# Attention: every row-maximum tile runs one quad ahead, and the second half's shift rows are turned at job 3 and sent before the next loads

## The chip, the cores and the metric

One core of a Trainium2 chip runs one program that holds a whole two-layer network. The metric is the device time of one execution in microseconds (us). Names used below: PE is TensorE (matmuls and transposes; PEld its weight loads), ACT is ScalarE, DVE is VectorE, POOL is GpSimd, SP is the engine that here does nothing but issue transfers, in program order. Every engine takes its own instructions in order and waits on semaphores.

## The reference

The program is a state-space layer, a feed-forward layer on selected tokens, an attention layer and a mixture of experts. The change is in the attention alone, which is

```
att = einsum('bhqd,bhkd->bhqk', q, k) / sqrt(32)      # 2 sequences, 16 heads, 1024 x 1024
att = where(causal, -1e9, att)
att = softmax(att, axis=-1)
out = einsum('bhqk,bhkd->bhqd', att, v)
```

The softmax takes the largest score of each query row away before the exponential. That largest score is the "shift" of the row.

## The kernel before, in words

The function `attend` works in eight **quads**, numbered 0 to 7 here: four heads at a time (group `c`) of one of two sequences (`b`), in the order (0,0), (0,1), (1,0), (1,1) and so on. Queries, keys and the other operands of a quad lie in one of two buffers; while quad n is worked on, the next one is prepared in the other buffer.

The main work of a quad is 48 **jobs**, k = 0 to 47. A job is one score matmul of one head (`score`, L1435: a block of 128 keys against up to 512 queries, plus a small matmul that adds the causal mask on the diagonal, L1438) and one exponential on ACT (L1514). Jobs 0 to 15 belong to the first half of the queries and get narrower (512, 384, 256, 128 columns, four jobs each); jobs 16 to 47 belong to the second half. After every second job PE also does `weigh` (L1453), which multiplies the exponentials of the four heads of the step before with the values, or with ones for the row sums. Scores alternate between two PSUM buffers, so score k waits for exponential k - 2.

The shifts are found beforehand from **tiles**: 48 per quad (`tile`, L1415, on PE; `largest`, L1538 and L1540, on DVE), the first 16 for the first half of the queries, the other 32 for the second. Tiles run on two other PSUM buffers that also serve the **turning** of the shifts: DVE negates the maxima (`make_shift`, L1549 to L1556), PE transposes them (`turn_rows`, L1425), ACT copies them to SBUF (`read_rows`, L1501), and SP sends them with four small transfers into two extra rows of the query operand (`place_rows`, L1342), where the score matmul adds them up against rows of ones in the key operand. Job 0 needs the first half's rows, job 16 the second half's (`shift_in`).

In the kernel before, 42 tiles of the next quad (`AHEAD`) are spread over jobs 7 to 47 of a quad, by the widths of the jobs; the last 6 tiles of a quad (`TAIL`) run beside its own jobs 0 to 5, and the second half's shifts are turned at its own job 6. The order is written out by hand on every engine.

On SP, a quad first waits until all scores of the quad before are done, then issues 24 loads of the next quad's queries and keys (`load`, L1331: six of 128 KB for each head, head 0 first) and one of the values (`load_v`, L1335), then the second half's shift rows of the quad at hand, then the store of the quad before (L1347), then the first half's shift rows of the next quad. A tile's first use of a head waits for that head's six loads (`qk_in`, checked on PE in `tile`). POOL meanwhile fills a scratch tensor of another layer with zeros, three transfers of 512 KB each time DVE has normalised a half quad (`normalise`; L1389).

Of the kernel before, what the change touches and what calls it, by code (L numbers as in the profile page):

```python
# [24 lines left out]
Z = 1  # L25
# [1218 lines left out]
def attend(nc, a, late_weights):  # L1244
# [7 lines left out]
    TILES = [(h, t, 0) for h in range(HG) for t in range(TT)]  # L1252
    TILES += [(h, t, part) for h in range(HG) for t in range(TT, NQT) for part in range(2)]
    N_LOW = HG * TT
    TAIL = 6
    ROW_JOBS = (N_LOW, len(TILES) + 1)
    K_ROWS = 3 * HD
    K_ALL = K_ROWS + 2
# [3 lines left out]
    with Scope(nc, "att") as s:  # L1262
# [22 lines left out]
        ps_o = s.ps("ps_o", [P, NO, CH])  # L1285
        ps_l = s.ps("ps_l", [P, NO, CH])

        consts, small_ok, cast_ok, z_ok, w_in = (s.sem(n) for n in ("consts", "small_ok", "cast_ok", "z_ok", "w_in"))
        s_full, exp_ok, a_full, top_ok, topm_ok, first_ok, shift_ok, r_full, rows_ok = (s.sem(n) for n in (
            "s_full", "exp_ok", "a_full", "top_ok", "topm_ok", "first_ok", "shift_ok", "r_full", "rows_ok"))  # L1290
        pv_ok, turned_ok, inv_ok, rec_ok, norm_ok = (s.sem(n) for n in ("pv_ok", "turned_ok", "inv_ok", "rec_ok", "norm_ok"))
# [17 lines left out]
            quad(NHG - 1, 1, (NHG - 1, 0), None)  # L1309


        AHEAD = len(TILES) - TAIL
        width = [CH - span(k // HG)[0] for k in range(JOBS)]
        upto = lambda k: AHEAD * sum(width[TAIL + 1:k + 1]) // sum(width[TAIL + 1:])

        def tiles_ahead(k):

            return range(upto(k - 1), upto(k)) if k > TAIL else range(0)

        def ring(j):  # L1320

# [2 lines left out]
        @block.sync  # L1324
        def _(sp):
            def load(c, b):
                part = slice(b * L, (b + 1) * L)
                for h in range(HG):
                    for dst, name, parts in ((q, "s_q", (0, 0, 1)), (kT, "s_k", (0, 1, 0))):
                        for n, which in enumerate(parts):  # L1330
                            sp.dma_start(dst[n * HD:(n + 1) * HD, b, h, :],  # L1331
                                         a[name][bass.ds(c, 1), which, h * HD:(h + 1) * HD, part].rearrange("g d t -> (g d) t")).then_inc(qk_in[b][h], 16)

            def load_v(c, b):
                sp.dma_start(v_rows[:, b, :, :], a["s_v"][b * L:(b + 1) * L, bass.ds(c * P, P)].rearrange(  # L1335
                    "(t p) n -> p t n", p=P)).then_inc(v_in[b], 16)

            def place_rows(c, b, half):

                s.hold(sp, rows_ok, Z + (c * B + b) * NCH + half + 1)  # L1340
                for h in range(HG):
                    sp.dma_start(q[K_ROWS:K_ALL, b, h, half * CH:(half + 1) * CH],  # L1342
                                 shift_rows[2 * h:2 * h + 2, b, half, :]).then_inc(shift_in[b][half], 16)

            def store(c, b):
                s.hold(sp, norm_ok, Z + NO + (c * B + b + 1) * NCH)
                sp.dma_start(a["s_o"].rearrange("(r x) d -> r (x d)", x=T // D)[bass.ds(c * P, P), b * L:(b + 1) * L],  # L1347
                             oT[:, b, :]).then_inc(o_out[b], 16)

            def quad(c, b, before, after):  # L1350
                g = c * B + b
                if after:

                    s.hold(sp, s_full, Z + g * JOBS)
                    load(*after)

                    s.hold(sp, pv_ok, Z + g * len(STEPS) * 2)
                    load_v(*after)
                else:
                    for w, name in late_weights:  # L1360
                        sp.dma_start(w[:, :, :], a[name].rearrange("(k p) n -> p k n", p=P)).then_inc(w_in, 16)
                place_rows(c, b, 1)
                if before:
                    store(*before)
                if after:
                    place_rows(*after, 0)

            sp.dma_start(mask[:, :], a["c_mask"][:, L - CH:L]).then_inc(consts, 16)
            sp.dma_start(ident[:, :], a["c_ident"]).then_inc(consts, 16)
            load(0, 0)  # L1370
            load_v(0, 0)
            place_rows(0, 0, 0)
            over_quads(sp, quad)
            store(NHG - 1, 1)
            for b in range(B):
                sp.wait_ge(o_out[b], Z + NHG * 16)
            sp.wait_ge(w_in, Z + len(late_weights) * 16)

        @block.gpsimd
        def _(pool):  # L1380
            nc.gpsimd.memset(zeros[:, :, :], 0.0).then_inc(z_ok, 1)
            pool.wait_ge(z_ok, Z + 1)
            N_Z = N_TILES * SLOT_TILE // Z_ROWS
            PER = N_Z // (NHG * B * NCH - 1) + 1
            with pool.Fori(0, N_Z // PER) as i:

                s.hold(pool, norm_ok, Z + NO + i + 1)
                for n in range(PER):
                    nc.gpsimd.dma_start(rows(a["s_xs"], (i * PER + n) * Z_ROWS, Z_ROWS), zeros[:, :, :]).then_inc(z_out, 16)  # L1389
            for n in range(N_Z // PER * PER, N_Z):  # L1390
                nc.gpsimd.dma_start(rows(a["s_xs"], n * Z_ROWS, Z_ROWS), zeros[:, :, :]).then_inc(z_out, 16)
            pool.wait_ge(z_out, N_Z * 16)

        @block.tensor
        def _(pe):
            def ring_free(g, r):

                if r >= 2 and r - 2 not in ROW_JOBS:
                    j = r - 2 - (r - 2 > N_LOW)
                    pe.wait_ge(top_ok, Z + g * len(TILES) + j + 1)  # L1400
                elif r >= 2:
                    pe.wait_ge(rows_ok, Z + g * NCH + 1)
                elif r == 0:
                    pe.wait_ge(top_ok, Z + g * len(TILES))
                else:
                    pe.wait_ge(rows_ok, Z + g * NCH)

# [47 lines left out]
                last.then_inc(pv_ok, 1)  # L1455

            pe.wait_ge(consts, Z + 32)
            for j in range(AHEAD):
                if j == N_LOW:
                    turn_rows(0, 0, 0)  # L1460
                tile(0, 0, j)
            pe.wait_ge(cast_ok, Z + 2)
            pe.wait_ge(small_ok, Z + 4)

            def quad(c, b, before, after):
                for k in range(JOBS):
                    step, h = k // HG, k % HG
                    if k == 0:
                        pe.wait_ge(shift_in[b][0], Z + (c + 1) * HG * 16)
                    if k == TT * HG:  # L1470
                        pe.wait_ge(shift_in[b][1], Z + (c + 1) * HG * 16)
                    score(c, b, k)
                    if k < TAIL:
                        tile(c, b, AHEAD + k)
                    if k == TAIL:
                        turn_rows(c, b, 1)
                    if after:
                        for j in tiles_ahead(k):
                            if j == N_LOW:
                                turn_rows(*after, 0)  # L1480
                            tile(*after, j)
                    last = (c, b, step - 1) if step else before and (*before, len(STEPS) - 1)
                    if last and h % 2:
                        weigh(*last, h == 3)
# [6 lines left out]
        def _(act):  # L1491
# [13 lines left out]
            def quad(c, b, before, after):  # L1505
                g = c * B + b
                for k in range(JOBS):
                    step, h = k // HG, k % HG
                    lo, hi = span(step)
                    act.wait_ge(s_full, Z + g * JOBS + k + 1)  # L1510

                    if h == 0:
                        act.wait_ge(pv_ok, Z + (g * len(STEPS) + step - 1) * 2 if step or before else Z)
                    nc.scalar.activation(p[:, step % 2, h, lo:hi], ps_s[:, k % NS, lo:hi], ACT.Exp, scale=SCALE).then_inc(exp_ok, 1)  # L1514
                    if k == TAIL:
                        read_rows(c, b, 1)
                    if after and N_LOW in tiles_ahead(k):
                        read_rows(*after, 0)
# [4 lines left out]
        def _(dve):  # L1523
            nc.vector.nop().then_inc(norm_ok, NO)
            nc.vector.nop().then_inc(r_full, NCH)
            nc.vector.memset(ones[:, :], 1.0).then_inc(small_ok, 1)
            nc.vector.memset(kT[K_ROWS:K_ALL, :, :, :], 1.0).then_inc(small_ok, 3)
            dve.wait_ge(consts, Z + 32)

            def largest(c, b, j):  # L1530
# [12 lines left out]
            def make_shift(c, b, half):  # L1543

                g = c * B + b
                dve.wait_ge(top_ok, Z + g * len(TILES) + (len(TILES) if half else N_LOW))
                top = top0
                if half:
                    nc.vector.tensor_tensor(topm[:, :, :], top1[:, :, :, 0], top1[:, :, :, 1], ALU.max).then_inc(topm_ok, 1)  # L1549
# [19 lines left out]
                dve.wait_ge(o_out[b], Z + c * 16)  # L1569
                nc.vector.tensor_tensor(oT[:, b, half * CH:(half + 1) * CH], ps_o[:, half, :], rec[:, :], ALU.mult).then_inc(norm_ok, 1)  # L1570

            for j in range(AHEAD):
                if j == N_LOW:
                    make_shift(0, 0, 0)
                largest(0, 0, j)

            def quad(c, b, before, after):
                for k in range(JOBS):
                    if k < TAIL:
                        largest(c, b, AHEAD + k)  # L1580
                    if k == TAIL:
                        make_shift(c, b, 1)
                        if before:
                            normalise(*before, 1)
                    if after:
                        for j in tiles_ahead(k):
                            if j == N_LOW:
# [944 lines left out]
```

## Time and profile before

| what | us |
|---|---|
| median of three runs (3165.99 to 3179.08) | 3166.08 |
| the profiled execution, its own time | 3171.81 |
| its span, first to last instruction | 3170.1 |
| busy over the span: PE, DVE, ACT, POOL | 2358.0, 1866.3, 990.8, 964.2 |

Times of single instructions below are us from the start of the span. The attention jobs run from 1985 to 2458, the tiles of quad 0 ahead of them from 1949. The granted clock is the share of TensorE's full 2.4 GHz that the chip gave it: 1.00 or, at 1.2 GHz, 0.50. An idle time in square brackets is how long the engine stood still before an instruction, with what it waited for behind the arrow.

### The profile page before, as it was taken

Reading aid. Unit: us, or ns where it says so; the run is one execution under the profiler, and the core shown is the slowest. Engines: PE = TensorE matmul, PEld = TensorE weight load, DVE = VectorE, ACT = ScalarE, POOL = GpSimd, SP = SyncE. Lnnn points to the kernel's source line nnn. Section 1 sums busy time; section 2 is a strip of 40 time slices with the busy share of each in tenths; the row PEclk is TensorE's granted clock in tenths of the full one; section 3 lists DMA queues with packets and bytes.
Section 4 is the critical chain, followed back from the end, with each engine's and each line's share of the span. In section 5 each row is a group of like instructions: output and inputs, shape, how many; then the busy total and the mean of one; then the engine's idle time right before and its main releaser. Section 6 shows DMA issues by size and latency. Waiting matters only on the chain. (4 is left out here: it accounts for less than half of the span.)

```text
span 3170.1 us, 33390 instructions
## 1 busy us (share of the span) xinstructions
PE 2358.0 (74%) x9729; PEld 1353.9 (43%) x9729; DVE 1866.3 (59%) x2342; ACT 990.8 (31%) x1419; POOL 964.2 (30%) x549
## 2 busy tenths in 40 slices
PE   7999566666666676582699496889889589249992
PEld 3444222222222222272555374333343477249992
DVE  4777599999999999866000444544554531324443
ACT  3545233323323323221210210333344121036661
POOL 1111276666666666402100200000000021234345
PEclk9999889989989999896799797977899789679996
DMA  3443567666567576256300455332241621368876
GB/s 137 157 153 144 191 226 217 192 209 224 162 215 215 165 231 216 92 210 227 111 27 10 178 200 179 103 113 95 93 133 61 244 83 41 117 225 278 282 269 246
DMA packets 245269, 528.80 MB, mean 167 GB/s; under 512 B 22724, under 2 KB 77140, under 8 KB 244532
## 3 DMA queue, kind: packets, MB, share of 16 engines
q1 hardware_dynamic: 233028, 486.23, 46.0%
q0 software_dynamic: 12144, 41.43, 3.5%
q8 instruction: 43, 0.70, 0.1%
q14 instruction: 54, 0.44, 0.0%
HBM read 367.75 MB, written 159.57 MB: 166 GB/s over the span
## 5 line engine op out<-in xcount | busy, mean ns | idle before, releaser
L596 POOL TENSOR_TENSOR scan_inp<-scan_du,scan_b_bc 128x1024 f32<-128x1024 f32 x256 | 601.3, 2353 | 373.8 <-DVE scan_h L611 308.0
L611 DVE TENSOR_TENSOR_SCAN scan_h<-scan_decay,scan_inp 128x1024 f32<-128x1024 f32 x256 | 582.1, 2278 | 36.3 <-POOL scan_inp L596 35.9
L673 PE MATMUL scan_ps_y<-scan_hc,scan_ident 128*128 128x512 f32 x1024 | 514.0, 626 | 75.8 <-DVE scan_y L623 75.8
L582 ACT ACTIVATE scan_decay<-scan_delta,scan_a_cur 128x1024 f32<-128x1024 f32 x256 | 286.1, 1118 | 639.9 <-DVE scan_h L611 639.9
L655 PE MATMUL scan_ps_c<-scan_cs,scan_sel 96*128 96x512 bf16 x512 | 161.2, 398 | 269.1 <-DVE scan_hc L635 236.5
L635 DVE TENSOR_TENSOR scan_hc<-scan_h,scan_ps_c 128x1024 f32<-128x1024 f32 x256 | 306.1, 1196 | 46.8 <-PE scan_ps_c L655 46.8
L673 PEld LDWEIGHTS scan_ps_y<-scan_hc,scan_ident 128*128 128x128 f32 x1024 | 203.4, 200 | 256.8 <-issue 137.4
L1514 ACT ACTIVATE att_p<-att_ps_s 128x512 f32<-128x512 f32 (+3 forms) x384 | 177.6, 489 | 299.6 <-PE att_ps_s L1438 155.6
L655 PEld LDWEIGHTS scan_ps_c<-scan_cs,scan_sel 96*128 96x128 bf16 x512 | 34.4, 100 | 477.9 <-DVE scan_hc L635 421.5
L1415 PE MATMUL att_ps_a<-att_kT,att_q 96*128 96x512 f32 (+3 forms) x384 | 169.9, 466 | 53.0 <-DVE att_top L1540 17.1
L1540 DVE CUSTOM_DVE_ANT_0 att_junk<-att_ps_a,att_mask 128x128 f32<-128x128 f32 (+3 forms) x256 | 123.4, 488 | 145.1 <-PE att_ps_a L1415 142.8
L2321 DVE TENSOR_TENSOR moe_wgu_lo<-moe_wgu,moe_wgu_hi 128x1024 fp32r<-128x1024 f32 x62 | 73.2, 1222 | 208.6 <-ACT moe_wgu_hi L2246 208.6
L1435 PE MATMUL att_ps_s<-att_q,att_kT 98*128 98x512 f32 (+3 forms) x384 | 164.4, 450 | 23.0 <-DMA att_q<-att_shift_rows 22.9
L1435 PEld LDWEIGHTS att_ps_s<-att_q,att_kT 98*128 98x128 f32 x384 | 79.9, 210 | 162.2 <-ACT att_p L1514 78.1
L273 PE MATMUL proj_ps_a<-proj_xnT,proj_w_in 128*128 128x512 f32 x320 | 142.8, 606 | 2.8 <-ACT proj_z L371 2.1
L273 PE MATMUL proj_ps_v<-proj_xnT,proj_w_in 128*128 128x512 f32 x288 | 129.2, 598 | 9.7 <-DVE proj_c_res L432 9.7
L2305 POOL TENSOR_TENSOR moe_wd_lo<-moe_wd,moe_wd_hi 128x1024 fp32r<-128x1024 f32 x31 | 74.5, 2404 | 198.1 <-ACT moe_wd_hi L2267 198.1
L1538 DVE TENSOR_REDUCE att_top<-att_ps_a 128x1 f32<-128x512 f32 x128 | 88.5, 691 | 75.4 <-PE att_ps_a L1415 66.9
L1389 POOL DMA_DIRECT2D s_xs<-att_zeros x30 | 21.7, 735 | 351.3 <-DVE att_oT L1570 351.3
L1415 PEld LDWEIGHTS att_ps_a<-att_kT,att_q 96*128 96x128 f32 x384 | 88.4, 234 | 90.0 <-DVE att_top L1540 34.4
L1041 DVE TENSOR_TENSOR ffn_y<-ffn_ps_y,ffn_b 128x512 f32<-128x512 f32 x8 | 5.5, 692 | 199.7 <-PE ffn_ps_y L1008 199.7
L1008 PE MATMUL ffn_ps_y<-ffn_w,ffn_hT 128*128 128x512 f32 x256 | 110.4, 593 | 1.6 <-ACT ffn_hT L1026 1.6
(298 smaller groups left out, 4501.9 us busy)
## 6 DMA issues: line engine op xcount, KB each, us to landing
scan_b_bc<-s_b SPq DMA_DIRECT2D x256, 512.0 KB, 10.4
s_xs<-att_zeros POOLq DMA_DIRECT2D x31, 512.0 KB, 4.7
moe_xs<-s_xs SPq DMA_DIRECT2D x31, 512.0 KB, 5.6
moe_wgu<-in_wg SPq DMA_DIRECT2D x31, 512.0 KB, 3.9
moe_wgu<-in_wu SPq DMA_DIRECT2D x31, 512.0 KB, 4.7
moe_wd<-in_wd SPq DMA_DIRECT2D x31, 512.0 KB, 5.3
s_ys<-moe_y SPq DMA_DIRECT2D x31, 512.0 KB, 5.9
scan_cs<-s_c SPq DMA_DIRECT2D x48, 256.0 KB, 15.5
```

Of the source, the lines that this page charges most:

```text
L273: last = nc.tensor.matmul(dst, w_in[:, k, m * P:(m + 1) * P], xnT[:, ch, k, :], start=(k == 0), stop=(k == KD - 1))
L582: nc.scalar.activation(decay[:, n % RD, :], delta[:, b, :], ACT.Exp, scale=a_cur[:, b, n:n + 1]).then_inc(exp_ok, 1)
L596: nc.gpsimd.tensor_tensor(inp[:, n % R, :], du[:, b, :], b_bc[:, k, :], ALU.mult).then_inc(inp_ok, 1)
L611: nc.vector.tensor_tensor_scan(h[:, n % NH_, :], decay[:, n % RD, :], inp[:, n % R, :], 0.0, ALU.mult, ALU.add).then_inc(scan_ok, 1)
L635: nc.vector.tensor_tensor(hc[:, n % R, :], h[:, n % NH_, :], ps_c[:, :], ALU.mult).then_inc(hc_ok, 1)
L655: last = nc.tensor.matmul(ps_c[:, half * 512:half * 512 + 512], sel[:, n % 4, :], cs[:, b, n // 4, half * 512:half * 512 + 512], start=Tru ...
L673: last = nc.tensor.matmul(ps_y[:, half * 512:half * 512 + 512], ident[:, :], hc[:, n % R, half * 512:half * 512 + 512], start=(n == 0), st ...
L1008: last = nc.tensor.matmul(ps_y[:, t % NV, :], hT[:, f, t * P:(t + 1) * P], w2[:, f, :], start=(f == 0), stop=(f == KF - 1))
L1415: nc.tensor.matmul(ps_a[:, ring(j) % NA, 0:n], q[0:K_ROWS, b, h, t * P:(t + 1) * P].bitcast(F32R), kT[0:K_ROWS, b, h, k:k + n].bitcast(F32 ...
L1435: last = nc.tensor.matmul(ps_s[:, k % NS, lo:hi], kT[:, b, h, kb * P:(kb + 1) * P].bitcast(F32R), q[:, b, h, half * CH + lo:half * CH + hi ...
L1514: nc.scalar.activation(p[:, step % 2, h, lo:hi], ps_s[:, k % NS, lo:hi], ACT.Exp, scale=SCALE).then_inc(exp_ok, 1)
L1540: nc.vector.tensor_tensor_reduce(junk[:, j % NA, 0:n], src, mask[:, CH - n:CH], 1.0, -HIGH, ALU.add, ALU.max, dst).then_inc(top_ok, 1)
```

## The change

All 48 tiles of a quad now run in the quad before, over jobs 7 to 45 (`FROM`, `TO`), and those of quad 0 ahead of its first job. Jobs 0 to 6 carry no tiles. The second half's shifts are made by DVE at the head of the quad and turned by PE at k = 2 (`TURN_AT`), and SP's quad begins with sending them, ahead of the loads of the next quad. The rows of ones are set by POOL instead of DVE, under a semaphore of their own, and the count of `top_ok` starts 128 higher.

```diff
-    TAIL = 6
+    TURN_AT = 2
+    FROM, TO = 7, 46
+    TOP_0 = Z + 8 * 16
...
-        AHEAD = len(TILES) - TAIL
         width = [CH - span(k // HG)[0] for k in range(JOBS)]
-        upto = lambda k: AHEAD * sum(width[TAIL + 1:k + 1]) // sum(width[TAIL + 1:])
+        upto = lambda k: len(TILES) * sum(width[FROM:k + 1]) // sum(width[FROM:TO])
         def tiles_ahead(k):
-            return range(upto(k - 1), upto(k)) if k > TAIL else range(0)
+            return range(upto(k - 1), upto(k)) if FROM <= k < TO else range(0)
...
             def quad(c, b, before, after):       # SP
                 g = c * B + b
+                place_rows(c, b, 1)
                 if after:
                     s.hold(sp, s_full, Z + g * JOBS)
...
-                place_rows(c, b, 1)
                 if before:
                     store(*before)
...
+            nc.gpsimd.memset(kT[K_ROWS:K_ALL, :, :, :], 1.0).then_inc(rows_of_ones_ok, 1)
...
-            for j in range(AHEAD):               # PE, ahead of quad 0
+            for j in range(len(TILES)):
...
                     score(c, b, k)
-                    if k < TAIL:
-                        tile(c, b, AHEAD + k)
-                    if k == TAIL:
+                    if k == TURN_AT:
                         turn_rows(c, b, 1)
...
-                    if k == TAIL:                # ACT
+                    if k == TURN_AT:
                         read_rows(c, b, 1)
...
-            nc.vector.memset(kT[K_ROWS:K_ALL, :, :, :], 1.0).then_inc(small_ok, 3)
...
             def quad(c, b, before, after):       # DVE
+                make_shift(c, b, 1)
                 for k in range(JOBS):
-                    if k < TAIL:
-                        largest(c, b, AHEAD + k)
-                    if k == TAIL:
-                        make_shift(c, b, 1)
-                        if before:
-                            normalise(*before, 1)
+                    if k == FROM - 1 and before:
+                        normalise(*before, 1)
```

SP, in the loop that does quads 1 to 6, from the last load of queries and keys on, before (`att_q<-s_q` and `att_kT<-s_k` are loads, `att_q<-att_shift_rows` is `place_rows`, L99 is a wait that the scope's `hold` makes):

```order
L1331 DMA att_q<-s_q 32x1024
L1331 DMA att_kT<-s_k 32x1024 x3
L99 ISA
L1335 ISA
L1335 DMA att_v_rows<-s_v 128x8x128
L99 ISA
L1342 DMA att_q<-att_shift_rows 2x512 x4
L1347 ISA
L1347 DMA s_o<-att_oT 128x1024
```

And now, from the head of the loop on (the change adds lines, so `load` is L1333 and `place_rows` L1344):

```order
L1309 ISA
L1344 DMA att_q<-att_shift_rows 2x512 x4
L99 ISA
L1333 ISA
L1333 DMA att_q<-s_q 32x1024 x2
L1333 ISA
L1333 DMA att_q<-s_q 32x1024
L1333 DMA att_kT<-s_k 32x1024 x3
```

The four transfers of the second half's shift rows stood behind all 24 loads and the values, and now stand ahead of the first load.

PE, jobs 5 to 7 in the same loop, before (`att_ps_s` is a score, `att_ps_a` with `att_kT` a tile, with `att_ident` the turning, `att_ps_o` and `att_ps_l` are `weigh`):

```order
L1435 MATMUL att_ps_s<-att_q,att_kT 128x384
L1438 MATMUL att_ps_s<-att_ident_b,att_mask_b 128x128
L1400 REGISTER_ALU
L1415 MATMUL att_ps_a<-att_kT,att_q 128x512
L1446 ISA
L1448 ISA
L1453 MATMUL att_ps_o<-att_p,att_v_rows 32x512 x4
...
L1425 MATMUL att_ps_a<-att_ident,att_shift 8x128 x4
...
L1415 MATMUL att_ps_a<-att_kT,att_q 128x128
```

And now, jobs 2, 3 and 7 (`score` is L1439, `tile` L1419, `turn_rows` L1429, `weigh` L1457):

```order
L1439 MATMUL att_ps_s<-att_q,att_kT 128x512
L1442 MATMUL att_ps_s<-att_ident_b,att_mask_b 128x128
L1404 REGISTER_ALU
L1427 ISA
L1429 MATMUL att_ps_a<-att_ident,att_shift 8x128 x4
...
L1457 MATMUL att_ps_l<-att_p,att_ones 32x128 x4
...
L1415 ISA
L1408 ISA
L1419 MATMUL att_ps_a<-att_kT,att_q 128x128
L1457 MATMUL att_ps_l<-att_p,att_ones 32x512 x4
```

The turning moved from job 6 to job 2, the tiles of the quad's own last six are gone from jobs 0 to 5, and the first tile of the next quad (128x128, with its wait for that quad's head 0) still stands at job 7, ahead of `weigh`.

## Rows read from the trace of the kernel before

**Rows 1.** Stretches, quads 0, 1, 3, 5: us, busy of five engines, clock, DMA share, GB/s.

```profile
1985.31:2040.36 55.05, 50.38 (x314) 22.62 (x313) 30.37 (x92) 23.29 (x50) 2.25 (x3) 0.93 0.08 30
2040.36:2105.25 64.89, 56.31 (x332) 24.88 (x329) 31.59 (x93) 23.43 (x50) 4.32 (x6) 0.82 0.36 115
...
2168.18:2236.37 68.19, 61.72 (x333) 26.50 (x329) 31.77 (x93) 23.72 (x50) 4.32 (x6) 0.75 0.34 109
...
2300.61:2357.56 56.95, 50.67 (x332) 22.42 (x328) 31.72 (x93) 23.10 (x50) 2.87 (x4) 0.94 0.36 112
```

**Rows 2.** Who waited for whom, 1945 to 2460: total, times, longest (us).

```profile
PE att_ps_s L1435 <- DMA att_q<-att_shift_rows: 22.9, 5, 6.6
```

**Rows 3.** Timeline of SP's issues in quad 2, from 2105.25: start, us.

```profile
2104.89 1.31 SPq L1331 DMA_DIRECT2D att_q<-s_q  x3
...
2118.47 3.80 SPq L1342 DMA_DIRECT2D att_q<-att_shift_rows  x4
...
2142.34 2.44 SPq L1342 DMA_DIRECT2D att_q<-att_shift_rows  x4
```

**Rows 4.** Stretches of 2 us in quad 2, columns as in rows 1.

```profile
2107.00:2109.00 2.00, 2.00 (x17) 1.11 (x18) 1.41 (x5) 1.24 (x3) 0.00 (x0) 1.00 0.80 240
...
2117.00:2119.00 2.00, 2.00 (x25) 1.12 (x24) 0.82 (x3) 1.02 (x4) 0.00 (x0) 1.00 1.05 408
...
2125.00:2127.00 2.00, 1.16 (x3) 1.04 (x4) 0.00 (x0) 0.24 (x1) 0.00 (x0) 0.50 0.13 50
```

**Rows 5.** Timeline of PE in quad 2: turning, first tile of quad 3, job 16.

```profile
2111.59 0.60 PE L1425 MATMUL att_ps_a<-att_ident,att_shift 128*8 128x128 f32 x4 [0.27 <-DVE att_shift L1556]
...
2112.25 0.31 PE L1415 MATMUL att_ps_a<-att_kT,att_q 96*128 96x128 f32 x1
...
2125.84 0.79 PE L1435 MATMUL att_ps_s<-att_q,att_kT 98*128 98x512 f32 x1 [6.58 <-DMA att_q<-att_shift_rows]
```

**Rows 6.** Stretches from job 16 to job 28 of quads 0, 1, 3, 6.

```profile
2001.79:2018.86 17.07, 13.63 (x85) 5.95 (x81) 11.40 (x37) 7.34 (x13) 2.25 (x3) 1.00 0.25 94
2060.24:2083.77 23.53, 22.03 (x81) 9.40 (x81) 11.40 (x37) 7.69 (x13) 2.16 (x3) 0.53 0.19 70
...
2187.97:2212.55 24.58, 23.08 (x82) 9.48 (x82) 11.44 (x37) 7.69 (x13) 2.16 (x3) 0.50 0.21 79
...
2374.14:2395.03 20.89, 18.71 (x81) 7.90 (x81) 11.49 (x37) 7.46 (x13) 0.00 (x0) 0.67 0.05 12
```

**Rows 7.** Timeline of ACT in quad 2: first exponentials, copy of the turned rows.

```profile
2105.97 1.09 ACT L1514 ACTIVATE att_p<-att_ps_s 128x512 f32<-128x512 f32 x2 [1.01 <-PE att_ps_s L1438]
...
2112.22 0.57 ACT L1501 COPY att_shift_rows<-att_ps_a 8x512 f32<-8x512 f32 x1 [0.38 <-PE att_ps_a L1425]
```

**Rows 8.** Timeline of the first loads of quad 0 and its first tiles.

```profile
1943.48 1.35 SPq L1331 DMA_DIRECT2D att_q<-s_q  x3
...
1949.37 0.77 PE L1415 MATMUL att_ps_a<-att_kT,att_q 96*128 96x128 f32 x2 [16.02 <-DMA att_kT<-s_k]
...
1951.99 1.14 PE L1415 MATMUL att_ps_a<-att_kT,att_q 96*128 96x384 f32 x2 [1.85 <-DVE att_top L1540]
```

**Rows 9.** Stretches from job 16 to job 47: quad 5, quad 7 (no tiles).

```profile
2319.02:2356.53 37.51, 33.11 (x210) 14.17 (x206) 22.46 (x65) 15.46 (x31) 0.00 (x0) 1.00 0.10 39
2429.62:2453.49 23.87, 23.77 (x170) 8.46 (x166) 2.37 (x4) 14.39 (x30) 0.00 (x0) 1.00 0.01 1
```

**Rows 10.** Timeline of POOL in quad 2, and sizes of transfers, KB each, us to landing.

```profile
2114.79 2.16 POOL L1389 DMA_DIRECT2D s_xs<-att_zeros  x3 [43.86 <-DVE att_oT L1570]
...
s_xs<-att_zeros POOLq DMA_DIRECT2D x31, 512.0 KB, 4.7
att_q<-s_q SPq DMA_DIRECT2D x96, 128.0 KB, 3.1
```

**Rows 11.** Timeline of PE: pairs of tiles ahead of quad 0.

```profile
1981.15 1.11 PE L1415 MATMUL att_ps_a<-att_kT,att_q 96*128 96x512 f32 x2 [0.68 <-DVE att_top L1538]
1982.84 1.26 PE L1415 MATMUL att_ps_a<-att_kT,att_q 96*128 96x512 f32 x2 [0.57 <-DVE att_top L1538]
```

More of the change, by code:

```diff
@@ L1286, in attend @@
         ps_l = s.ps("ps_l", [P, NO, CH])
-        consts, small_ok, cast_ok, z_ok, w_in = (s.sem(n) for n in ("consts", "small_ok", "cast_ok", "z_ok", "w_in"))
+        consts, small_ok, rows_of_ones_ok, cast_ok, z_ok, w_in = (s.sem(n) for n in (
+            "consts", "small_ok", "rows_of_ones_ok", "cast_ok", "z_ok", "w_in"))
         s_full, exp_ok, a_full, top_ok, topm_ok, first_ok, shift_ok, r_full, rows_ok = (s.sem(n) for n in (
@@ L1380, in _ @@
         def _(pool):
+            nc.gpsimd.memset(kT[K_ROWS:K_ALL, :, :, :], 1.0).then_inc(rows_of_ones_ok, 1)
+            pool.wait_ge(rows_of_ones_ok, Z + 1)
             nc.gpsimd.memset(zeros[:, :, :], 0.0).then_inc(z_ok, 1)
@@ L1399, in ring_free @@
                     j = r - 2 - (r - 2 > N_LOW)
-                    pe.wait_ge(top_ok, Z + g * len(TILES) + j + 1)
+                    pe.wait_ge(top_ok, TOP_0 + g * len(TILES) + j + 1)
                 elif r >= 2:
@@ L1403, in ring_free @@
                 elif r == 0:
-                    pe.wait_ge(top_ok, Z + g * len(TILES))
+                    pe.wait_ge(top_ok, TOP_0 + g * len(TILES))
                 else:
@@ L1462, in _ @@
             pe.wait_ge(cast_ok, Z + 2)
-            pe.wait_ge(small_ok, Z + 4)
+            pe.wait_ge(small_ok, Z + 1)
+            pe.wait_ge(rows_of_ones_ok, Z + 1)
             def quad(c, b, before, after):
@@ L1525, in _ @@
             nc.vector.nop().then_inc(r_full, NCH)
+            for n in range(8):
+                nc.vector.nop().then_inc(top_ok, 16)
             nc.vector.memset(ones[:, :], 1.0).then_inc(small_ok, 1)
-            nc.vector.memset(kT[K_ROWS:K_ALL, :, :, :], 1.0).then_inc(small_ok, 3)
             dve.wait_ge(consts, Z + 32)
@@ L1545, in make_shift @@
                 g = c * B + b
-                dve.wait_ge(top_ok, Z + g * len(TILES) + (len(TILES) if half else N_LOW))
+                dve.wait_ge(top_ok, TOP_0 + g * len(TILES) + (len(TILES) if half else N_LOW))
                 top = top0
@@ L1570, in normalise @@
                 nc.vector.tensor_tensor(oT[:, b, half * CH:(half + 1) * CH], ps_o[:, half, :], rec[:, :], ALU.mult).then_inc(norm_ok, 1)
-            for j in range(AHEAD):
+            for j in range(len(TILES)):
                 if j == N_LOW:
```

## The prediction

> **What bounds the kernel now.** The page's chain of waits reaches only into the program's last stage, so I went stage by stage: first who waited for whom within the attention, then the attention cut at job 0 of each quad, then single timelines of one quad. The reader is to see three things.
>
> First, quads that do the same work take different times [rows 1]: 55.05 us (quad 0) and 56.95 (quad 5) against 64.89 and 68.19 (quads 1 and 3; quads 2, 4 and 6 lie between these). PE, which takes all its work in order, is the engine that sets them: between job 0 and job 48 it is busy for 50 to 62 us of them, DVE for about 31, ACT for about 23.
>
> Second, part of the difference is a wait: five times, in quads 1, 2, 3, 4 and 6, PE stands before job 16 for the second half's shift rows, 22.9 us in all, 6.6 at most [rows 2]. Quad 2 shows why. SP starts the loads at 2104.89 and reaches the rows' transfers at 2118.47 [rows 3]; the DMA engines work at 0.80 to 1.05 of their capacity until the queue is drained at about 2125 [rows 4]; job 16 starts at 2125.84, after 6.58 us [rows 5]. The rows are tiny (8 x 512 numbers) but land with the last of some 5 MB.
>
> Third, the rest of the difference is TensorE's clock. Quads 0 and 5 had a granted clock of 0.93 and 0.94, quads 1 and 3 of 0.82 and 0.75 [rows 1], and the same twelve jobs, 16 to 28, took 17.07 us at 1.00 but 23.53, 24.58 and 20.89 at 0.53, 0.50 and 0.67 [rows 6], just behind those waits. A wait of PE so costs 3.8 to 7.5 us more than itself; I take 5.7, the middle, since of the two quads not shown one lies near each end.
>
> **What is removed.** The rows are now sent before the loads, when the DMA engines have nothing else, and ten jobs earlier than they are needed. The five waits go: -22.9 us. If nothing takes their place, so do the five slow stretches behind them: 5 x 5.7 = -28.5.
>
> **What takes its place: the first tile of the next quad.** SP is one queue, and the loads now stand behind rows that do not exist when the quad begins. When do the loads start? Count from job 0. ACT begins the first exponential at +0.7 and does two in 1.1 [rows 7]; the third score needs the first exponential done (two buffers), at +1.3, so its own exponential runs from about +2.0 to +2.6. PE's transposes (0.6 us [rows 5]) behind the third score are done by then, and ACT's copy adds 0.57 [rows 7]: the rows exist at +3.2. SP issues them in 2.44 us when the queue is free [rows 3]; the first load starts at about +5.85. Before, it started at -0.36 (2104.89 against job 0 at 2105.25).
>
> When does head 0 land? In an idle queue, at the very start of the attention, PE could begin its first tile 5.89 us after the first load's issue (1943.48 to 1949.37 [rows 8]). So head 0 is there at +11.7 (5.85 + 5.89); before it was at about +5.5, in time for the first tile of the next quad at +7.0 (2112.25 [rows 5]).
>
> When does PE want it? The tile still stands at job 7, but six tiles ahead of it are gone. From job 16 to job 47 quad 5 does 37 tiles and quad 7 none, so a tile costs PE (37.51 - 23.87) / 37 = 0.369 us where PE is the limit [rows 9], so six cost at most 2.2; at least 0, if the exponentials set the pace of jobs 0 to 6. I take 1.4, nearer the first, because ACT in quad 2 still idles 1.01 us before its first exponentials and 0.38 before the copy [rows 7]. PE so reaches the tile at +5.6 and stands **6.1 us** (bounds 4.7 and 6.9) in each of the seven quads that have a successor, quads 0 and 5 included, which do not wait today: 7 x 6.1 = +42.7. Behind the tile stand `weigh` and score 8, so everything waits. In quad 0 the loads lose most: they went out while its own tiles still ran ahead of job 0, and now wait for its job 2.
>
> The clock was low behind the waits of today [rows 1, 6], so I give each of the seven the same 5.7: +39.9. (The bounds are 0, if the clock holds, and 7.5.) The Trainium skill, "TensorE: Matmul & The Clock Gate", section "Part 1: The HAM clock gate", has the throttled state as the default and activity as what releases it; by that rule the place of a wait does not matter, only that PE stands, and the sum keeps the 39.9, where a reading that ties the slow clock to the wide jobs 16 to 28 would drop it.
>
> **The zero fills.** In quads 1 to 5 POOL's three fills of 512 KB follow the normalising of the quad before: they began at 2114.79, 9.5 us after job 0 and behind most loads [rows 10]. DVE's normalising no longer stands behind the turning at job 6 and needs only `weigh` at job 3, so I put them three jobs, some 3 us, sooner, at about +6, together with head 0's six loads of 128 KB. Alone the loads move at 240 GB/s, with the fills all together 408 [rows 4]. If both share evenly, head 0's 0.79 MB takes 3.9 us and not 3.3, 0.6 more; if the fills went first, 1.57 MB / 408 = 3.9 more; if the loads are through in time, 0. I take 1.0, near the even share: 5 x 1.0 = +5.0 (0 to 19.5). The Trainium skill, "DMA: Bandwidth & Descriptors", section "Queues, rings and completion order", says that a DMA engine takes turns between the queues with work, a packet at a time; by that the price would be the 0.6, and the sum 2 us lower.
>
> **Moved tiles.** The own last six tiles leave jobs 0 to 6: -1.4 in each of eight quads, -11.2. Seven quads take six more of their successor's into jobs 7 to 45, mostly at PE's limit: 7 x 6 x 0.369 = +15.5. Quad 0's last six run ahead of its first job, where a pair takes 1.69 us (1981.15 to 1982.84 [rows 11]): +5.1. The rows of ones leave DVE, behind which PE stood 1.85 us once [rows 8]; the next heads' loads were only just there, so between 0 and -1.9, and I take -0.5. On POOL they lie under the first tiles, and the first score is some 36 us away (1949.37 to 1985.31 [rows 1, 8]). The late weights now go out behind quad 7's rows; the 23.87 us from its job 16 to its job 47 alone [rows 9] cover the four of them, and nothing in the attention uses them.
>
> **The sum.** -22.9 - 28.5 + 42.7 + 39.9 + 5.0 - 11.2 + 15.5 + 5.1 - 0.5 = +45.1. Against the profiled execution's own 3171.8 that gives 3216.9; it was 5.7 above the median of the runs, so I forecast 3166.1 + 45.1 = **3211 us**, slower by 1.4%. A difference of 0.5% (16 us) is about what can be told from no change.
>
> **The rivals.**
> - *The clock does not fall behind a wait at job 7.* For it: narrow jobs follow, not the wide ones of [rows 6]. Against it: each stretch shown behind a wait was slow. Then the 39.9 is gone: +5.2, 3171 us. 13%. The rule of the Trainium skill on the clock gate, above, speaks against it too.
> - *No wait at job 7: faster.* The mechanism is head 0 landing by +5.6. It needs loads that start at -0.3 as before, or a PE that comes 6 us later; SP's order speaks against it, and for it only that I could have the pace of jobs 0 to 6 wrong. It decides for the change where the wait and its slow clock together fall below (42.7 + 39.9 - 45.1) / 7 = 5.4 us a quad, so at under 5.4 with a good clock. With none: 45.1 - 42.7 - 39.9 - 5.0 = -42.5, 3124 us. 10%.
> - *The fills go ahead of the loads.* 19.5 instead of 5.0: +59.6, 3226 us. For it: the longest wait on the rows, 6.58 us [rows 5], was in a quad with fills. Against it: the loads are issued first. 7%.
> - The forecast itself: 70%. Its own range, waits of 4.7 to 6.9 and a slow clock of 3.8 to 7.5, is 3188 to 3229.
>
> The range of 8 in 10 leaves out the faster rival and the top end: 3166 to 3230. Faster by over 0.5%: 10%. Within 0.5%: 14%, the good-clock rival and an edge of the forecast. Slower: 76%.
>
> **What the profile after would show.** The wait on the shift rows gone from job 16; in its place seven waits of the tile line on the loads of `att_q` or `att_kT`, at job 7, of about 6 us; SP's four row transfers at +3.3 of each quad and the first load near +5.9; quads 0 and 5 at 65 us or more; slow clock from about job 7 into job 20. The forecast is wrong if PE does not stand at job 7, stands there for under 4 us, or if the clock stays at 1.00 across the wait.

## The result, and the profile after

The changed kernel takes 3236.02 us (median of four runs, 3231.93 to 3239.14) against 3170.76 for the kernel before on the same chip: a ratio of 1.0202, 95% interval 1.0173 to 1.0231. It is slower by 65 us where 45 were forecast, and 6 us above the top of the range; 4.7 us of the distance to the 3211 are the kernel before itself, from whose 3166.1 the forecast started. The profiled execution took 3237.15 us.

The new wait stands where the forecast put it. This row is from the view of who waited for whom in the changed kernel, over the attention's jobs (total, times, longest); the row of [rows 2], the wait for the shift rows, has no successor in it:

```profile
PE att_ps_a L1419 <- DMA att_kT<-s_k: 51.3, 7, 9.0
```

Seven waits of the first tile of the next quad for head 0, one in each quad that has a successor. The timeline of quad 2, which begins at 2128.47, shows how one comes about (start, us; compare [rows 3, 5, 7, 10]):

```profile
2130.93 0.56 ACT L1504 COPY att_shift_rows<-att_ps_a 8x512 f32<-8x512 f32 x1
...
2131.58 2.38 SPq L1344 DMA_DIRECT2D att_q<-att_shift_rows  x4
...
2134.33 1.32 SPq L1333 DMA_DIRECT2D att_q<-s_q  x3
2134.89 2.16 POOL L1393 DMA_DIRECT2D s_xs<-att_zeros  x3 [40.34 <-DVE att_oT L1574]
...
2142.33 0.47 PE L1419 MATMUL att_ps_a<-att_kT,att_q 96*128 96x128 f32 x1 [8.04 <-DMA att_kT<-s_k]
```

The copied rows exist 3.0 us into the quad, SP sends them at +3.1, the first load goes out at +5.86, the zero fills at +6.4, and head 0 lands at +13.9 after PE has stood 8.04 us. The quads as a whole, cut at job 0 as in [rows 1] (length, busy of five engines, granted clock, DMA share, GB/s; quads 0, 1, 3 and 5):

```profile
1987.82:2055.34 67.52, 58.51 (x314) 25.07 (x313) 30.92 (x95) 23.88 (x50) 2.24 (x3) 0.80 0.28 79
2055.34:2128.47 73.13, 59.90 (x332) 26.51 (x329) 31.58 (x94) 23.57 (x50) 4.31 (x6) 0.79 0.31 102
...
2200.41:2270.19 69.78, 55.76 (x332) 23.89 (x329) 32.00 (x96) 23.35 (x50) 4.31 (x6) 0.85 0.34 106
...
2343.38:2413.41 70.03, 55.83 (x332) 23.88 (x329) 31.85 (x96) 23.35 (x50) 2.87 (x4) 0.85 0.29 91
```

Quads 0 and 5, which did not wait before, have become 12.5 and 13.1 us longer; quad 1 8.2, quad 3 1.6. In quads 0 and 5 that is more than their new waits of 3.5 and 8.4 us: inside a quad, some work has become slower too. (In quads 1 and 3 a wait of 9.0 and 7.8 us replaces one of 5.9 and 2.5, and quad 3 ran at a clock of only 0.75 before.) Which part, the runs below tell.

### The profile page after: what moved, and what is told of

The parts are those of the page before. It is cut to its first block and busy times, and to the rows that moved or that the text cites. A ratio compares the mean times of both kernels' runs of the same rounds, so it can differ in the third digit from the quotient of the medians.

```text
span 3235.4 us, 33567 instructions
## 1 busy us (share of the span) xinstructions
PE 2385.3 (74%) x9729; PEld 1365.0 (42%) x9729; DVE 1859.0 (57%) x2341; ACT 991.3 (31%) x1419; POOL 970.1 (30%) x550
## 5 line engine op out<-in xcount | busy, mean ns | idle before, releaser
L611 DVE TENSOR_TENSOR_SCAN scan_h<-scan_decay,scan_inp 128x1024 f32<-128x1024 f32 x256 | 582.1, 2279 | 36.5 <-POOL scan_inp L596 36.1
L1419 PE MATMUL att_ps_a<-att_kT,att_q 96*128 96x512 f32 (+3 forms) x384 | 169.6, 479 | 111.2 <-DMA att_kT<-s_k 68.4
L1439 PE MATMUL att_ps_s<-att_q,att_kT 98*128 98x512 f32 (+3 forms) x384 | 167.9, 458 | 1.4
L1419 PEld LDWEIGHTS att_ps_a<-att_kT,att_q 96*128 96x128 f32 x384 | 88.4, 237 | 160.3 <-issue 66.0
L1439 PEld LDWEIGHTS att_ps_s<-att_q,att_kT 98*128 98x128 f32 x384 | 83.0, 219 | 151.3 <-issue 83.9
```

The source lines that it names most:

```text
L611: nc.vector.tensor_tensor_scan(h[:, n % NH_, :], decay[:, n % RD, :], inp[:, n % R, :], 0.0, ALU.mult, ALU.add).then_inc(scan_ok, 1)
L1419: nc.tensor.matmul(ps_a[:, ring(j) % NA, 0:n], q[0:K_ROWS, b, h, t * P:(t + 1) * P].bitcast(F32R), kT[0:K_ROWS, b, h, k:k + n].bitcast(F32 ...
L1439: last = nc.tensor.matmul(ps_s[:, k % NS, lo:hi], kT[:, b, h, kb * P:(kb + 1) * P].bitcast(F32R), q[:, b, h, half * CH + lo:half * CH + hi ...
```

## The experiments

Each kernel ran beside the kernel before on the same chip; the ratio is to that. The kernel before took 3169 to 3172 us there, so a difference of two experiments is good to some 3 us. Theory A is the forecast's own (SP's order makes head 0 late, and waits cost slow clock), B and C put the loss elsewhere.

**1. The rows behind the loads again, all else as changed.**

```diff
             def quad(c, b, before, after):       # SP
-                place_rows(c, b, 1)
...                                               # the loads, the values
+                place_rows(c, b, 1)
                 if before:
                     store(*before)
```

> The changed kernel with one thing undone: SP sends the second half's shift rows behind the loads again; tiles, turning at job 3 and all else stay. Theory A (SP's order is what costs: the loads come too late for the first tile at job 7): the wait of 8 us before the first tile is gone, the wait for the rows at job 16 is back at 5 to 8 us in quads 1 to 6, and what remains above the kernel before is the moved tiles alone, 10 to 25 us: 3180 to 3196. Theory B (48 tiles in 39 jobs crowd PE, DVE and the two PSUM buffers, and that is most of the loss): the time stays above 3215.

Measured: 3202.31 us, ratio 1.0107 (1.0082 to 1.0132). Between the two theories: PE no longer waits at job 7 and waits at job 16 again, in six quads:

```profile
PE att_ps_s L1439 <- DMA att_q<-att_shift_rows: 38.9, 6, 7.6
```

So the loss divides: 3169.1 (the kernel before, beside it) to 3202.3, **33 us, comes with the moved tiles** and all that moved with them (the turning, the normalising and with it the zero fills, the rows of ones), and 3202.3 to 3236.0, **34 us, with sending the rows ahead of the loads**. The second agrees with the forecast in its sum (-22.9 - 28.5 + 42.7 + 39.9 + 5.0 = +36.2) but not in its parts: from this kernel to the changed one the waits on transfers grew by 51.3 - 38.9 = 12.4 us, where the forecast had 42.7 + 5.0 - 22.9 = 24.8. The first was forecast at a quarter (-11.2 + 15.5 + 5.1 - 0.5 = +8.9). Part of the 33 is that the wait at job 16 itself grew from 22.9 to 38.9 us: without tiles in jobs 0 to 6 PE reaches job 16 about 1.2 us sooner, and quad 5, which had not waited, now does.

**2. Matmuls in the wait, to keep TensorE busy.** 24, and in a second run 38, matmuls whose result nobody reads, in quads 1 to 6.

```diff
+                        if k == FROM and before:
+                            ring_free((c * B + b) + 1, 0)
+                            for n in range(24):          # 38 in the second
+                                nc.tensor.matmul(ps_a[:, 0, :], q[0:K_ROWS, b, 0, 0:P].bitcast(F32R),
+                                                 kT[0:K_ROWS, b, 0, 0:CH].bitcast(F32R), start=True, stop=True)
                         for j in tiles_ahead(k):
```

> The changed kernel with 24 matmuls of 512 columns in front of the first tile at job 7 of quads 1 to 6, into a PSUM buffer that is free then; they compute nothing that is used and take about 6 us at full clock, so they lie inside the wait of 8 us that PE has there. Nothing else changes. Theory A (the wait also lowers TensorE's clock, and that costs 8 to 10 us in each of the six quads): the clock stays at 1.00 behind job 7 and the kernel gets faster by 35 to 60 us, 3176 to 3200. Theory B (the slow stretches behind job 7 come from crowded tiles and not from the clock): no change, 3230 to 3240.

Measured: 3232.60 us, ratio 1.0204 (1.0178 to 1.0229), no change. It does not decide: 24 matmuls left waits of 3.0 to 3.9 us in five quads. Only in quad 6 did they fill the wait, and the quad fell from 69.66 to 62.36 us.

> As the run with 24 idle-filling matmuls, but 38 of them: 24 took 5.6 us and left 3.0 to 3.9 us of waiting in quads 1 to 5, in which the clock still fell; only quad 6, where they filled the wait, got faster (69.66 to 62.36 us). Theory A (a wait before job 7's tile costs about 6 us of slow clock on top): no wait of over 1 us is left before the first tile, quads 1 to 5 lose the slow clock behind it, and the kernel gets faster than the changed one by 25 to 45 us. Theory B (the clock falls in any case at jobs 20 to 24, where PE waits 2 us for DVE's normalising, so what is won at job 8 is lost there): under 12 us.

Measured: 3222.16 us, ratio 1.0165 (1.0138 to 1.0192), 14 us less than the changed kernel (12 by the ratios), so close to theory B's limit and far from A. Quad 4 shows one reason; the stretches are jobs 8 to 16 and jobs 20 to 24 (columns as above), first of the changed kernel, then with the 38 matmuls:

```profile
2287.31:2297.78 10.47, 10.47 (x57) 5.00 (x53) 2.43 (x10) 2.62 (x8) 0.00 (x0) 0.50 0.86 236
2303.70:2314.16 10.46, 8.65 (x36) 3.61 (x32) 6.62 (x20) 2.96 (x5) 2.15 (x3) 0.61 0.40 151
```

```profile
2278.89:2284.78 5.89, 5.89 (x57) 3.07 (x53) 2.22 (x9) 2.34 (x8) 0.00 (x0) 1.00 1.00 265
...
2288.97:2300.82 11.85, 9.48 (x35) 3.40 (x31) 6.94 (x20) 2.96 (x5) 2.16 (x3) 0.62 0.37 139
```

Kept busy, TensorE does jobs 8 to 16 at full clock, 4.6 us faster. But in jobs 20 to 24 the clock is low in both. In the changed kernel it has been low here since job 7; with the 38 matmuls it falls at job 21, after PE has stood 2.09 us while DVE normalises the first half. The wait at job 7 is so not alone in lowering it.

The time does not show all that the matmuls won, for they brought a loss of their own. This wait is not in the changed kernel:

```profile
PE att_ps_s L1439 <- issue: 6.8, 2, 4.0
```

PE stands ahead of job 0 of quads 3 and 5, where the loop starts its next round, for nothing that the profile shows (`issue`), and jobs 0 to 6 behind it ran at a clock of 0.50, in 8.71 us each instead of 6.33 and 6.12: 11.8 us in all. Over quads 1 to 6, jobs 8 to 20 became 27 us shorter, 4.5 a quad, and jobs 20 to 28 took 101 us in both kernels, so theory B's loss there did not come in the sum. By these stretches the slow clock behind job 7 cost near the lower end of theory A; the time of the whole kernel does not decide.

**3. The zero fills away from the loads.** POOL sends six after each first half instead of three after each half.

```diff
-            PER = N_Z // (NHG * B * NCH - 1) + 1
+            PER = 2 * (N_Z // (NHG * B * NCH - 1) + 1)
-                s.hold(pool, norm_ok, Z + NO + i + 1)
+                s.hold(pool, norm_ok, Z + NO + i * 2 + 1)
```

> The changed kernel with POOL's zero fills moved: six after the first half of quads 0 to 4 is normalised, and none beside the loads at the head of a quad. Theory A (the fills share the DMA engines with head 0's loads and cost 2 to 3.5 us in quads 1 to 5): the waits before the first tile fall from 7.8 to 9.0 us to the 5.6 of quad 6, and the time by 12 to 25 us, 3211 to 3224. Theory B (head 0's loads are served first, the fills cost at most 1 us a quad): under 5 us.

Measured: 3223.57 us, ratio 1.0163 (1.0135 to 1.0192), 12 us less; theory A, at its edge. The waits at job 7 in that run:

```profile
PE att_ps_a L1419 <- DMA att_kT<-s_k: 36.1, 7, 5.7
```

51.3 - 36.1 = 15.2 us, of which 14.5 lie in the five quads with fills (42.2 against 27.7), 2.9 each. Without fills head 0 comes as forecast, at +11.0 to +12.1 (+11.7); with them it comes 3 us later, where 1.0 was taken. The two did not share evenly: from +8 to +13 of quad 2 of the changed kernel (2136.5 to 2141.5) the fills' queue moved 1.25 MB and the loads' 0.52, where in this run, without fills beside them, the loads moved 1.25 in the same 5 us.

**4. The rows between the loads.** The loads are split so that the rows go out behind heads 0 and 1, with the changed tiles, and behind heads 0 to 2, with the changed and with the old tiles.

```diff
                     s.hold(sp, s_full, Z + g * JOBS)
-                    load(*after)
+                    load(*after, range(2))               # range(3) in the two others
+                    place_rows(c, b, 1)
+                    load(*after, range(2, HG))           # range(3, HG)
```

> The changed kernel with SP's order split: the loads of heads 0 and 1, then the second half's shift rows, then the loads of heads 2 and 3. Theory A: neither the wait at job 7 nor that at job 16 remains, and with them go their slow stretches; the tiles' own cost stays: 3120 to 3145, faster than the kernel before by 25 to 50 us. Theory B (crowded tiles): no faster than the kernel before.

Measured: 3176.30 us, ratio 1.0018 (1.0005 to 1.0031). Theory A falls here: the waits at jobs 7 and 16 are gone, and still it is no faster than the kernel before. Five waits of 2.2 to 3.5 us for head 2 remain, 13.5 us in all; alone they do not make up the rest, as 3176 less 13.5 is still above theory A's 3145.

> The kernel before, tiles and turning as they were, with one edit: SP sends the second half's shift rows between the loads of heads 2 and 3. Theory C (in the changed order of tiles itself, 48 of them in 39 jobs behind job 7, lies a cost of 4 to 6 us in each of seven quads, which the forecast had at 0.8): with the old tiles and no wait on rows or loads the quads take 52 to 56 us, the kernel 3115 to 3140, well below the 3176 of the changed kernel with split loads. Rival (the cost lies in the waits alone, tiles cost what the forecast said): 3160 to 3176, like the changed kernel with split loads.

Measured: 3132.96 us, ratio 0.9884 (0.9861 to 0.9906), as theory C said: with the **old** tiles the same idea wins 38 us. No wait of PE on rows or loads is left in the attention.

> The changed kernel with the shift rows between the loads of heads 2 and 3, so with SP's order of the 3133 us kernel, but 48 tiles ahead and turning at job 3. The waits of 2.2 to 3.5 us for head 2, which the split behind two heads had in quads 1 to 5, should go. What is left against 3133 is then the order of the tiles alone. Theory C (the moved tiles cost 4 to 6 us in each of seven quads, however SP is ordered): 3160 to 3172. Rival (the waits for head 2 were the difference): 3133 to 3145.

Measured: 3176.94 us, ratio 1.0019 (1.0005 to 1.0033), just above theory C's span. With SP's order the same in both, the moved tiles and what moved with them cost 44 us. The wait for head 2 is gone, and one for the rows has come for it:

```profile
PE att_ps_s L1441 <- DMA att_q<-att_shift_rows: 14.1, 5, 3.4
```

These five quads are the five with fills. In quad 2 the fills start at +6.4 and job 16, held by the rows, at +16.2; with the old tiles the fills start at +9.5, and job 16 at +13.9 without a wait. So PE does not only come sooner, the rows also land later; no run has the moved tiles and the rows between the loads without the earlier fills.

Quad 6 of these two kernels has neither fills nor any wait on a transfer, so it shows the tiles alone. The stretches are jobs 0 to 8, 8 to 16, 16 to 20, 20 to 28 and 28 to 47 (columns as above), first with the old tiles, then with the moved ones:

```profile
2319.79:2328.02 8.23, 7.96 (x63) 3.71 (x59) 5.84 (x16) 4.65 (x9) 0.00 (x0) 1.00 0.88 230
2328.02:2333.72 5.70, 5.70 (x56) 2.98 (x52) 2.77 (x11) 2.44 (x8) 0.00 (x0) 1.00 0.67 182
2333.72:2337.13 3.41, 3.15 (x29) 1.78 (x26) 2.07 (x9) 1.87 (x4) 0.00 (x0) 1.00 0.67 180
2337.13:2352.23 15.10, 12.09 (x61) 4.71 (x57) 9.34 (x29) 5.47 (x10) 0.00 (x0) 0.89 0.17 55
2352.23:2372.66 20.43, 19.51 (x128) 8.23 (x125) 11.07 (x28) 8.17 (x18) 0.00 (x0) 1.00 0.54 199
```

```profile
2361.78:2368.64 6.86, 6.70 (x58) 3.10 (x54) 2.73 (x7) 4.48 (x9) 0.00 (x0) 1.00 0.86 221
2368.64:2374.51 5.87, 5.87 (x57) 3.06 (x53) 2.22 (x9) 2.34 (x8) 0.00 (x0) 1.00 0.73 177
2374.51:2378.70 4.19, 3.56 (x30) 1.96 (x26) 2.56 (x13) 2.20 (x4) 0.00 (x0) 1.00 0.67 191
2378.70:2395.11 16.41, 13.38 (x62) 5.24 (x58) 10.33 (x29) 5.25 (x9) 0.00 (x0) 0.79 0.15 54
2395.11:2417.65 22.54, 20.87 (x132) 8.97 (x129) 12.86 (x34) 8.33 (x18) 0.00 (x0) 1.00 0.00 0
```

Six tiles leave jobs 0 to 8 and win 1.37 us there, 0.23 each. They cost 0.17 + 0.78 + 1.31 + 2.11 = 4.4 us later, some of the 1.31 being clock (0.79 against 0.89). In the last stretch, at full clock in both, 23 tiles stand in place of 19 and take 2.11 us more, 0.53 each, and PE is idle for 1.7 us instead of 0.9: the tiles share two PSUM buffers, and DVE is busy for 12.86 us instead of 11.07.

**5. No tiles where DVE normalises.** Jobs 20 to 22 carry none, in the split kernels with changed and with old tiles.

```diff
         width = [CH - span(k // HG)[0] for k in range(JOBS)]
+        for k in (20, 21, 22):
+            width[k] = 0
```

> The changed kernel with split loads (heads 0 and 1, the rows, heads 2 and 3), and no tiles on jobs 20, 21 and 22, so that PE does not stand for DVE while it normalises the first half; the same 48 tiles, denser elsewhere. Theory C1 (that wait of 2 us lets the clock fall in each quad, at jobs 20 to 28): the clock holds there, each of seven quads gets 3 to 5 us shorter, 3140 to 3155 against 3176. Theory C2 (density as such costs, wherever it lies): no gain, or a loss of up to 10 us.

Measured: 3167.93 us, ratio 0.9997 (0.9984 to 1.0010), 8 us less than without the gap, though the two intervals overlap a little: the sign of C1, not its size.

> The kernel before with the shift rows between the loads of heads 2 and 3, and no tiles on jobs 20, 21 and 22. Theory C1: like or a little faster than without the gap, 3105 to 3135, and the 2.1 us wait for DVE at job 20 gone. Theory C2: slower than without the gap.

Measured: 3119.85 us, ratio 0.9846 (0.9821 to 0.9872), within C1's span and 13 us below the same kernel without the gap, though here too the two intervals overlap. It is the fastest version run, 51.8 us below the kernel before. Its quad 1 takes 52.34 us at a granted clock of 1.00:

```profile
2037.53:2089.87 52.34, 48.48 (x333) 21.57 (x329) 30.99 (x93) 22.99 (x50) 4.31 (x6) 1.00 0.45 142
```

**6. Denser tiles, but the last six where they were.** The 3133 us kernel with its 42 tiles ahead on jobs 7 to 45.

```diff
-        upto = lambda k: AHEAD * sum(width[TAIL + 1:k + 1]) // sum(width[TAIL + 1:])
+        upto = lambda k: AHEAD * sum(width[TAIL + 1:k + 1]) // sum(width[TAIL + 1:46])
...
-            return range(upto(k - 1), upto(k)) if k > TAIL else range(0)
+            return range(upto(k - 1), upto(k)) if TAIL < k < 46 else range(0)
```

> The kernel of 3133 us (the kernel before with the rows between heads 2 and 3), its last six tiles still beside the quad's own jobs 0 to 5, but the 42 others on jobs 7 to 45 instead of 7 to 47. Theory C2 (density costs: more tiles for each job make PE stand for DVE): slower by 5 to 15 us. Theory C3 (what costs is that the six tiles leave jobs 0 to 5, where they were free, and come on top where PE is full; density as such is harmless): within 5 us of 3133.

Measured: 3133.65 us, ratio 0.9884 (0.9867 to 0.9900): no difference, theory C3. Dropping jobs 46 and 47 as places does no harm. What costs is then the six tiles more, which leave jobs in which they took 0.23 us each. That crowding adds to their price is not excluded: this kernel has 42 tiles in 39 jobs, the changed one 48.

## Why the prediction was wrong

The direction, the place and the cause of the new wait were right, and the wait was close to what the sum said: seven waits at job 7, 51.3 us against 42.7 + 5.0, with the first load at +5.86 (forecast +5.85), the fills at +6.4 (about +6), and PE without the six tiles 1.4 us sooner at job 7 (1.4). There is some luck in that sum: quad 0, whose first jobs ran at a clock of 0.50, waited only 3.5 us of the 6.1 given to it, and the quads with fills 7.8 to 9.0 instead of 7.1. Placing the rows ahead of the loads costs 34 us by experiment 1, forecast +36.2, with parts that differ. The size missed by 20 us, and the step that failed is **Moved tiles**.

- *Moved tiles, forecast +8.9 with quad 0's share, measured +33 with the rows behind the loads and +44 with the rows between them.* The price of 0.369 us was an average over the 37 tiles from job 16 to job 47; the six added ones came on top of a stretch that was full. Where it can be seen alone, in quad 6 of experiment 4, the move costs 3.0 us a quad and not 0.8, so about 21 us over seven quads instead of 6. That is most of the miss. The rest of the 33 and the 44 is not the tiles' own price, and how much of it belongs to the change stays open. PE waits longer at job 16, 38.9 us instead of 22.9 in experiment 1 and 14.1 instead of none in experiment 4, there with the earlier fills; I had put no price on that. Quad 0 took 67.09 us with the moved tiles in experiment 4, and 58.34 with the old ones, without a wait on a transfer in either, at a clock of 0.74 and 0.85; but in experiment 5 it took 57.6 us with the moved tiles, its clock at 1.00 from job 8 on, so this may be chance. And of the difference of experiment 4's two profiled executions 5.8 us lie ahead of the first tile of quad 0 (1948.18 against 1942.39).
- *The zero fills, forecast 1.0 a quad, measured 2.9 (experiment 3).* The measured value lies near the upper bound of 3.9, fills first, and not near the even share of 0.6 that I took as a guide. "Queues, rings and completion order" of the Trainium skill's "DMA: Bandwidth & Descriptors" has a DMA engine take turns between queues a packet at a time; the trace does not contradict turns, but the equal bytes that I read out of them did not come (1.25 MB against 0.52).
- *The slow clock behind the new waits, 7 x 5.7 = +39.9.* The sum was about right; one price for every wait was too simple. At full clock jobs 8 to 20 take 10.06 us (5.87 + 4.19, quad 6 of experiment 4's last kernel); in the changed kernel they took 16.38 in quads 1, 2, 4 and 6 and 11.1 in quads 0, 3 and 5, where the clock rose again at job 9. That is 28 us, and job 7 itself took some 9 more than its waits: 37 of the 39.9. The length of the wait does not sort them: 16.38 stands behind 5.57 us in quad 6, 11.1 behind 8.35 in quad 5. The clock would have fallen at job 21 anyway, as the 38 matmuls show. The rule that I drew from the Trainium skill's "TensorE: Matmul & The Clock Gate" ("Part 1: The HAM clock gate"), that the place of a wait does not matter, holds as far as it goes: the wait ahead of narrow jobs lowered the clock too (0.50 in jobs 8 to 16 of four quads).
- *The slow clock behind today's waits, 5 x 5.7 = -28.5.* This was too large: with the old tiles and the rows between the loads (experiment 4) quads 1 to 4 and 6 became 43.2 us shorter, so 20 us beside the 22.9 of the waits and not 28.5, and quads 0 and 5 became 3.3 and 3.6 us longer, for which nothing was tried. The forecast's own range varied the price of a slow stretch for the seven new ones and not for these five.
- *Quad 0's last tiles ahead of its first job and the rows of ones, +5.1 - 0.5 = +4.6.* From its first tile to its first job quad 0 took 40.0 us (1947.81 to 1987.82) instead of 35.9, so +4.1. The first tile itself began 1.6 us sooner; it began between 1942.4 and 1950.2 in all the runs, so that is not shown to be the change's.

The rivals: "no wait at job 7" and "the clock holds" are refuted by the profile after; "the fills go ahead of the loads" is, at 2.9 a quad, three quarters true.

## What to carry to other kernels

In one in-order queue a transfer put ahead is a transfer put behind: ask what each one moved past was in time for, by how much, and send only the part with slack later. Here the rows between the third and the fourth head gave 38 us where the rows at either end cost a wait. And price a moved piece of work at its marginal cost where it arrives and where it leaves, not at the mean of its kind: a tile was worth 0.23 us in the jobs that six of them left and 0.53 in the last stretch that they came to.

## What the runs showed of the hardware

TensorE's clock can stay low while the engine is busy all the time: in jobs 8 to 16 of quad 4 of the changed kernel PE was busy for 10.47 of 10.47 us at a granted clock of 0.50, and with the 38 matmuls ahead of them the same jobs took 5.89 us at 1.00. A wait of 1.97 to 2.09 us, for DVE at job 21, was enough for it to fall in all seven quads of that kernel that carry tiles; after a wait of 2.12 us at the same job in quad 5 of the kernel before, it stayed at 1.00.

Zero fills that GpSimd sends took 1.25 MB of 5 us and the loads that SyncE sends 0.52 MB, while both were in flight; the loads moved 1.25 MB in such a stretch without fills (experiment 3).
